# 16-head attention rebuilt: 64-row tile pairs, two-bank reads, weighting for two key tiles at a time

**Profiler page.** How to read it: one execution, slowest core, us unless ns; L and a number is a source line. 1 busy time by engine, 2 the same in 40 slices (tenths; PEclk the granted TensorE clock), 3 DMA queues, 4 the chain that set the end, 5 groups by cost and what they waited for, 6 DMA issues and landing times. The chain is left out here.

```text
span 1801.4 us, 39931 instructions
## 1 busy us (share of the span) xinstructions
PE 1663.4 (92%) x9512; PEld 726.8 (40%) x9653; DVE 1341.7 (74%) x2803; ACT 1061.4 (59%) x1767; POOL 153.3 (9%) x488
## 2 busy tenths in 40 slices
PE   7999995997777999999999999999999999999976
PEld 3686883445443333333333333333333333332224
DVE  5656556456998899799799889979979988992025
ACT  2221112225663777777777777777777777778961
POOL 0000003002223000000000000000000000000110
PEclk9999997998998999999999999999999999999985
DMA  8531100110000000000000000000000000000000
GB/s 261 191 147 74 73 1 27 32 42 24 23 9 17 0 0 0 1 0 0 0 0 0 0 0 0 0 0 0 0 0 0 0 0 1 0 0 1 0 0 12
DMA packets 31650, 42.22 MB, mean 23 GB/s; under 512 B 4469, under 2 KB 27834, under 8 KB 30714
## 3 DMA queue, kind: packets, MB, share of 16 engines
q1 hardware_dynamic: 31610, 41.69, 6.9%
HBM read 41.16 MB, written 0.52 MB: 23 GB/s over the span
## 5 line engine op out<-in xcount | busy, mean ns | idle before, releaser
L1566 ACT ACTIVATE x_probs<-banks 128x512 f32<-128x512 f32 (+1 forms) x1530 | 847.4, 629 | 283.9 <-PE banks L1457 235.0
L1614 DVE TENSOR_REDUCE x_cmax<-banks 128x401 f32 x1792 | 895.5, 567 | 101.7 <-PE banks L1443 99.9
L1443 PE MATMUL banks<-kT,qa 128*128 (+1 forms) x1792 | 544.2, 335 | 15.9 <-issue 9.5
L1457 PE MATMUL banks<-x_qb,kT 128*128 128x512 bf16 (+1 forms) x1515 | 549.7, 382 | 8.3 <-ACT x_probs L1566 6.3
L1471 PE MATMUL banks<-x_probs,x_vt 128*32 128x512 f32 (+1 forms) x3264 | 436.0, 604 | 1.1 <-ACT x_probs L1566 1.1
L1457 PEld LDWEIGHTS banks<-x_qb,kT 128*128 (+2 forms) x1632 | 154.0, 97 | 468.9 <-issue 314.8
L1443 PEld LDWEIGHTS banks<-kT,qa 128*128 (+1 forms) x1792 | 174.8, 98 | 178.7 <-issue 59.6
L1414 POOL COPY x_vt<-v_nat 128x36 f32 (+1 forms) x408 | 88.1, 217 | 1067.0 <-PE banks L1471 1066.5
L1214 DVE TENSOR_REDUCE cmax<-banks 128x512 f32 (+2 forms) x208 | 129.6, 665 | 13.5 <-PE banks L1058 12.5
L496 ACT ACTIVATE a_pr<-a_ms,a_nmax 128x6404 f32<-128x6404 f32 x8 | 45.1, 5641 | 148.4 <-DVE a_nmax L393 148.4
L326 PE MATMUL banks<-a_pT,a_ctx 128*128 128x128 f32 (+1 forms) x816 | 109.7, 278 | 4.7 <-DVE a_pT L420 4.7
(11 more groups left out here) (234 smaller groups left out, 918.9 us busy)
## 6 DMA issues: line engine op xcount, KB each, us to landing
a_ms<-in_fside_1xSxS_dram SPq DMA_DIRECT2D x6, 3202.0 KB, 10.5
a_ms<-in_fside_1xSxS_dram SPq DMA_DIRECT2D x10, 512.0 KB, 4.5
a_chunk<-in_ctx_dram SPq DMA_DIRECT2D x12, 256.0 KB, 3.8
p_chunk<-in_ctx_dram SPq DMA_DIRECT2D x12, 256.0 KB, 2.8
a_ms<-in_fside_1xSxS_dram SPq DMA_DIRECT2D x1, 1154.0 KB, 5.6
m_w<-in_L_ffn_w_gate_dram SPq DMA_DIRECT2D x16, 64.0 KB, 1.9
m_w<-in_L_ffn_w_up_dram SPq DMA_DIRECT2D x16, 64.0 KB, 2.0
m_w<-in_L_ffn_w_down_dram SPq DMA_DIRECT2D x16, 64.0 KB, 1.9
```

The costliest lines, as they stand in the source:

```text
L1443: pe.matmul(ps[MAXB + j % MB][:, 0:PN], qa_flat[:, bass.ds(row * P, P)], kT_flat[:, bass.ds((hg * 2 + half) * NK + min(j * PN, NK - PN), PN)],
L1457: pe.matmul(ps[banks[s % len(banks)]][0:rows, :], kT_flat[:, bass.ds((hg * 2 + h // 2) * NK + kt * P, rows)], qb[:, qh, h, :], start=True, ...
L1566: nc.scalar.activation(probs[0:rows, s % PB:s % PB + count, :], big[0:rows, bank:bank + count, :], ACT.Exp).then_inc(probs_ready, count)
L1614: nc.vector.tensor_reduce(cmax[:, bass.ds(row, 1), j:j + 1].rearrange("p r j -> p (r j)"), ps[MAXB + j % MB][:, 0:PN], AX_X, ALU.max).then ...
```

**Timings so far.**

| what | us |
|---|---|
| time, median of 3 runs (1805.63 to 1806.13) | 1805.76 |
| span of the profiled execution | 1801.4 |
| of it TensorE busy (92%) | 1663.4 |
| VectorE busy (74%) | 1341.7 |
| ScalarE busy (59%) | 1061.4 |
| the stage: the first maxima split at | 576.8 |
| the first unit's output copied out of its bank at | 731.3 |
| the last unit's maxima split at | 1628.9 |
| the last unit's output copied out of its bank at | 1737.6 |

**Computes.**

```python
qh = (q @ Wq.T + bq).reshape(B, Nq, H, D).transpose(0, 2, 1, 3)    # H = 16 heads, D = 8
kh = (k @ Wk.T + bk).reshape(B, Nkv, H, D).transpose(0, 2, 1, 3)   # Nkv = 6404 keys
vh = (v @ Wv.T + bv).reshape(B, Nkv, H, D).transpose(0, 2, 1, 3)
attn = jax.nn.softmax(jnp.einsum('bhqd,bhkd->bhqk', qh, kh) * D ** (-0.5), axis=-1)
out = jnp.einsum('bhqk,bhkd->bhqd', attn, vh).transpose(0, 2, 1, 3).reshape(B, Nq, C)
return out @ Wo.T + bo
```

**Modification.** The stage's function is written anew. Pieces and scores use 64 rows (`half_of`, `half`): the two heads of a pair stand in the lower and upper 64 partitions, and their matmuls go to two banks; queries are no longer padded. Pieces come in pairs, 104 pairs of 494 keys a unit, two pairs of banks in turn, and one reduction on VectorE reads two banks. Exps read two banks, then one (three at a time in the last unit, with six banks). V is read from where it lies (`vn`), so GpSimd copies no tiles of it any more. The weighting is issued for two key tiles at every second tile; there are 15 probability tiles for 12. The copies of turned queries, and of the output out of its bank, are ScalarE's, in one piece each; loops over units and tiles are written out. The core of the diff:

```diff
-    PIECES = 16
-    PN = -(-NK // PIECES)
-    MB = 4
-    SB, PB, VB = 3, 12, 3
+    UNITS = G * QH
+    TILES = HG * KT
+    PIECES = 13
+    PN = 494
+    PAIR_ROWS = ROWS // 2
+    PER_UNIT = PAIR_ROWS * PIECES
+    PB = 15
+    LEAD = 4
+    SCB, ACC = 4, 7
+    SB = 3
+    TURN_AT, OUT_AT = 10, 3
+    LAST_TURN = KT - 2
...
+        def pieces_before(u, kt):
+
+            beside = KT - LEAD
+            if u == 0:
+                return min(kt * PER_UNIT // beside, PER_UNIT + max(0, kt - beside) * PER_UNIT // KT)
+            at = u * PER_UNIT + (kt + LEAD) * PER_UNIT // KT
+            return min(at, (UNITS - 1) * PER_UNIT)
...
+        WIDE_BANKS = [0, 1, 2, 4, 5, 6]
+
+        def score_bank(u, n):
+            return WIDE_BANKS[n % 6] if u == UNITS - 1 else SCB + n % SB
...
+            def group_free():
+                k = issued[0]
+                if k >= 2:
+                    pe.wait_ge(piece_maxed, k - 1)
+                return 2 * (k % 2)
+
+            def piece():
...
+                bank = group_free()
...
+                at = min(j * PN, NK - PN)
+                for i in range(2):
+                    half = slice(SLOT * i, SLOT * i + SLOT)
+                    mm = pe.matmul(ps[bank + i][:, 0:PN], qm[v % 2][half, pair, t * P:(t + 1) * P],
+                                   kT[half, (v // 2) * 2 + pair, at:at + PN], start=True, stop=True)
+                mm.then_inc(piece_ready, 1)
...
+            def score(u, n):
+                kt, h = divmod(n, HG)
+                hg = u // QH
+                if u == UNITS - 1:
...
+                elif n % SB == 0:
+                    if u > 0 or n > 0:
+                        pe.wait_ge(probs_ready, u * TILES + n - 1)
+                elif n % SB == 2:
+                    if u > 0 or n > SB:
+                        pe.wait_ge(probs_ready, u * TILES + n - 2)
+                half = half_of(h)
+                rows = tile_rows(kt)
+                pe.matmul(ps[score_bank(u, n)][0:rows, :], kT[half, hg * 2 + h // 2, kt * P:kt * P + rows],
+                          qb[half, u % 2, h // 2, :], start=True, stop=True).then_inc(scores_ready, 1)
+
+            def weigh(u, kt):
+                hg = u // QH
+                rows = tile_rows(kt)
+                pe.wait_ge(probs_ready, u * TILES + (kt + 1) * HG)
...
+                for h in range(HG):
+                    mm = pe.matmul(ps[ACC][32 * h:32 * h + HD + 1, :], vn[0:rows, kt, hg * HG + h, :],
+                                   probs[0:rows, (u * TILES + kt * HG + h) % PB, :], start=kt == 0, stop=kt == KT - 1,
+                                   skip_group_check=True)
+                mm.then_inc(pv_done, HG)
...
+            for u in range(UNITS):
+                for kt in range(KT):
...
+                    first, last = pieces_before(u, kt), pieces_before(u, kt + 1)
+                    score(u, kt * HG)
+                    score(u, kt * HG + 1)
+                    pieces_until((first + last) // 2)
+                    score(u, kt * HG + 2)
+                    score(u, kt * HG + 3)
+                    pieces_until(last)
+                    if kt % 2 == 1:
+                        if kt > 1:
+                            weigh(u, kt - 2)
+                        weigh(u, kt - 1)
+                    elif kt == 0 and u > 0:
+                        weigh(u - 1, KT - 2)
+                        weigh(u - 1, KT - 1)
+                    if kt == TURN_AT and u + 2 < UNITS:
+                        turn_for_maxima(u + 2)
+                    if kt == OUT_AT and u > 0:
+                        turn_output(u - 1)
+                    if kt == LAST_TURN and u + 1 < UNITS:
+                        turn_for_scores(u + 1)
...
+            def exp(u, n, count):
+                rows = tile_rows(n // HG)
+                act.wait_ge(scores_ready, u * TILES + n + count)
...
+                bank = score_bank(u, n)
+                at = (u * TILES + n) % PB
+                nc.scalar.activation(probs[0:rows, at:at + count, :], big[0:rows, bank:bank + count, :],
                                      ACT.Exp).then_inc(probs_ready, count)
...
+                    count = SB - n % SB if wide else 2 if n % SB == 0 else 1
...
+                    if u > 0 and n - count < 5 <= n:
+                        keep_output(u - 1)
+                    if u + 2 < UNITS and n - count < TURN_AT * HG + 5 <= n:
+                        keep_queries(qm[u % 2][:, :, :], turned_bank(u, TURN_AT), qm_turned, u + 2, qm_kept)
+                    if u + 1 < UNITS and n - count < LAST_TURN * HG + 5 <= n:
+                        keep_queries(qb[:, (u + 1) % 2, :, :], turned_bank(u, LAST_TURN), qb_turned, u + 2, qb_kept)
...
+                nc.vector.tensor_reduce(cmax[:, first:first + QT + 1:QT, j:j + 1].rearrange("p r j -> p (r j)"),
+                                        big[:, bank:bank + 2, 0:PN], AX_X, ALU.max).then_inc(piece_maxed, 1)
```

More of the change, by code:

```diff
@@ L1342, in cross_attention_1 @@
 def cross_attention_1(nc, g, a):
+    G = HEADS // HG
     QH = S // BANK
-    PIECES = 16
-    PN = -(-NK // PIECES)
-    MB = 4
-    STEPS = HG * KT
-    SB, PB, VB = 3, 12, 3
[L1354 to L1361, removed]
+    UNITS = G * QH
[10 more added lines that the diff above has]
+    LAST_TURN = KT - 2
+    assert PIECES * PN >= NK and PN % 2 == 0 and TILES % SB == 0 and PB % SB == 0
     with ExitStack() as ctx:
@@ L1369, in sem @@
             return ctx.enter_context(nc.semaphore(name))
-        qb = sb("x_qb", [P, QH, HG, BANK], BF16)
+        qb = sb("x_qb", [P, 2, HG // 2, BANK], BF16)
+        qm = [g["qa"][:, 0:HG // 2, :], sb("x_qm", [P, HG // 2, BANK], BF16)]
         probs = sb("x_probs", [P, PB, BANK])
-        vt = sb("x_vt", [P, VB, HG, 32])
-        cmax = sb("x_cmax", [P, ROWS, PIECES])
+        cmax = g["cmax0"]
         nmax = sb("x_nmax", [P, ROWS])
         mleft = sb("x_mleft", [P, ROWS])
-        oT = sb("x_oT", [P, BANK])
+        oT = g["qa"][:, HG // 2:HG, :].rearrange("p a q -> p (a q)").bitcast(F32)
         rtotal = sb("x_rtotal", [P, QT, HG])
         ps, big = g["ps"], g["big"]
-        kT, vn, qn, on, qa = g["kT"], g["vn"], g["qn"], g["on"], g["qa"]
+        kT, vn, qn, on = g["kT"], g["vn"], g["qn"], g["on"]
         ident, identb = g["ident"], g["identb"]
[L1382 to L1386, removed]
+        acc_zeroed, bo_added = sem("x_acc_zeroed"), sem("x_bo_added")
+        qm_turned, qm_kept, qb_turned, qb_kept = sem("x_qmt"), sem("x_qmk"), sem("x_qbt"), sem("x_qbk")
         piece_ready, piece_maxed, max_split = sem("x_piece"), sem("x_maxed"), sem("x_max_split")
         scores_ready, probs_ready, pv_done = sem("x_scores"), sem("x_probs_ready"), sem("x_pv")
-        v_ready, oT_kept, o_turned, o_done = sem("x_v"), sem("x_oT_kept"), sem("x_o_turned"), sem("x_o_done")
+        oT_kept, o_turned, o_done = sem("x_oT_kept"), sem("x_o_turned"), sem("x_o_done")
         dve_step = sem("x_dve_step")
-        pe_passed, pool_passed = sem("x_pe_passed"), sem("x_pool_passed")
         block = ctx.enter_context(nc.Block())
@@ L1396, in tile_rows, with half_of, last_piece_of @@
             return P if kt < KF else KR
+        def half_of(h):
+            return slice(SLOT * (h % 2), SLOT * (h % 2) + SLOT)
+        def pieces_before(u, kt):
[4 more added lines that the diff above has]
+            return min(at, (UNITS - 1) * PER_UNIT)
+        def last_piece_of(v):
+            return (v * PER_UNIT - 1) if v > 0 else -1
+        WIDE_BANKS = [0, 1, 2, 4, 5, 6]
+        def score_bank(u, n):
+            return WIDE_BANKS[n % 6] if u == UNITS - 1 else SCB + n % SB
         @block.sync
@@ L1403, in _ @@
         def _(pool):
[L1404 to L1428, removed]
             pool.wait_ge(g["last"].loaded, 16 * g["last"].LOADS)
@@ L1435, in _ @@
         def _(pe):
[L1436 to L1526, removed]
-                weigh(u, KT - 2, KT - 2, banks)
-                if with_next:
-                    wait_alone(pe, max_split, next_u + 1, pe_passed)
-                    turn_queries(pe, qn, identb, next_u, ps[MAXB], qb_turned)
-                weigh(u, KT - 1, KT - 1, banks, KR)
-                if after is not None:
-                    turn_queries(pe, qn, identb, after, ps[MAXB + 2], qa_turned)
@@ new lines, in _, with turn @@
+            issued = [0]
+            freed = [None]
+            def turn(u, bank, done):
+                for pair in range(HG // 2):
+                    for t in range(QT):
+                        at = (u * QT + t) * HG + 2 * pair
+                        mm = pe.transpose(bank.bitcast(BF16)[:, (pair * QT + t) * P:(pair * QT + t + 1) * P],
+                                          qn[:, at:at + 2, :].rearrange("p h r -> p (h r)"), identb[:, :])
+                mm.then_inc(done, 1)
+            def group_free():
[3 more added lines that the diff above has]
+                return 2 * (k % 2)
@@ new lines, in piece @@
+            def piece():
+                k = issued[0]
```

(220 more changed lines are left out.)

3 lines of the change are left out of this document (1 added, 2 removed).

**Forecast.** The prediction took TensorE's queue, busy 96.97 of 100 us, to set the pace before the change, then slower turns through three score banks: 1806 + 71 + 20 + 10 = 1907 us; predicted 1905 us, range 1735 to 1965.

**After the run.** New time over old: 1.0936, so slower.

The changed kernel takes 1974.77 us (median of 4 runs, 1972.33 to 1976.67) against 1805.7 us before: 1.0936 times as long, 95% interval 1.0920 to 1.0951. The direction was forecast; the size was not, and the time lies above the range.

The account below looks back on a forecast made before the run.

Parts of the forecast that it names:

- The turn of a bank pair: Score banks, first seven units: score to exp 0.54 us, two-bank exp 1.02, next score 0.2; 1.76 us for three scores.
- 6.2 us per two key tiles against 5.8 before: First seven units: about 4.3 us for eight scores plus about 1.9 us of weighting, 6.2 us against 5.8.
- the 71 us: Forecast loss from slower key tiles: seven units of 51 tiles lose 178 x 0.4 = 71 us.
- the sum: Whole kernel: 1806 us before, plus 71 for key tiles, 20 for copies and 10 for the last unit, 1907 us.
- The copies among the exps: Query and output copies stand among the exps and pieces wait for them: 3 us more per unit, 20 us.
- The last unit: Last unit, with three banks per exp: loses perhaps 10 us.
- The weighting for two tiles outlasts the exps in flight: Weighting of two key tiles holds TensorE about 1.9 us, in which ScalarE runs out of scores.
- VectorE is not the limit, and TensorE has less to do: 104 two-bank reductions per unit, at most 1.21 us each, stay under 130 us; paired 64-row matmuls take work from TensorE.

**Why the forecast was right in direction and too small.**

**The main cause: exps of two banks in a ring of three.** The forecast was 1905 us, between 1735 and 1965. The kernel went from 1805.7 to 1974.77 us because one exp now reads two score banks while the scores have three in all. With exps of one bank put back in seven of the eight units, and all else as changed, it took 1809.44 us: 165 of the 169 us were gone. The width alone is not to blame: in its last unit the kernel before read two banks with each exp as well, but with six banks for the scores, and ScalarE was busy 103 of that unit's 109 us.

The cost comes in two ways. At full clock the turn through the banks holds the pace down, and the gaps that it leaves on TensorE bring TensorE's clock down as well. Counted in the traces of the first seven units, from weighting to weighting, over the turns in which the granted clock stayed at 1.00 and no copy of queries or output stood among the exps (twice one tile's mean where each tile is weighted by itself, as before the change):

| kernel | two key tiles at full clock, mean us | granted clock over seven units | unit, mean us |
|---|---|---|---|
| before | 5.78 | 1.00 | 150.3 |
| changed | 5.97 | 0.89 | 170.1 |
| changed, exps of one bank | 5.52 | 0.97 | 146.4 |
| changed, weighting at every tile | 5.92 | 0.97 | 155.2 |
| changed, both of these | 5.28 | 0.99 | 137.5 |
| changed, some pieces computed three times | 6.24 | 0.96 | 165.6 |

By the same count, exps of one bank gave back about 80 us in turns at full clock and about 70 us in turns in which the clock had fallen; the rest of the 165 lies in turns with copies.

**The turn of a bank pair: right in kind, too long.** The forecast added up 0.54 us from score to exp, 1.02 us of exp and 0.2 us to the next score, 1.76 us for three scores. In the trace it is 1.55 and 1.58 us.

**"6.2 us per two key tiles against 5.8 before": right in sign, half as large.** At full clock it was 5.97 against 5.78. Over the seven units that is about 34 us of the 71 us that the forecast had here.

**The step that failed: the sum had no term for TensorE's clock.** It priced the weighting at 1.9 us throughout, from rows in which TensorE was 97% busy and the granted clock 1.00. The change itself makes the gaps after which the clock falls: near 1007 us in the trace, where TensorE had worked 0.87 us of the last 2.5, the granted clock went from 2.4 to 1.2 GHz, and the next weighting took 3.00 us where it otherwise takes 1.90. Over 500 us the granted clock was 0.89; with two levels, 1.00 and 0.50, that is 22% of the time at the lower one. In the seven units, 82 turns of two key tiles without a copy had the lower clock for a part and took 6.91 us in the mean instead of 5.97. That makes an estimate of 77 us, the largest part of the 139 us by which the seven units grew. A run bears this out. Computing some pieces three times, about 0.4 us more work per key tile, raised the clock to 0.96 and left 11 such turns of the 82; the added work slowed the turns at full clock from 5.97 to 6.24 us, and still the kernel became 35 us faster, 1939.41 us. So the clock's fall costs at least 35 us. The Trainium skill (TensorE: Matmul & The Clock Gate, section A second HAM failure mode: psum-queue depth-cycling) tells of a kernel that cycles through PSUM banks, in which short idle times of TensorE let its clock swing between the two levels. The trace agrees: 1.00 and 0.50 by turns, and none of the gaps ahead of the fall near 1007 us was as long as 1 us.

**The copies among the exps: right in sign.** The forecast had 3 us a unit, 20 us. The 18 spans from weighting to weighting that hold a copy cost about 53 us above the pace at full clock, against 22 us for the 6 such spans of the kernel before: 31 us more. All 18 had the lower clock for a part, so this is the price of copies and clock together.

**The last unit: right in sign, mis-sized.** The forecast had 10 us more; it was 36 (108.7 to 144.6 us). With exps of one bank in that unit alone it took 118.0 us, and the kernel 1948.51. An exp of 1450 ns over three banks frees all three at once, and the weighting has to wait for it too.

**How near the sum came, and luck.** Without the 77 us of the clock, the measured parts are about 34, 31 and 36 us, 101 in all, and the forecast had 71, 20 and 10, also 101. That the two sums are equal is luck: the first part was half of what was forecast, the others larger, and the clock has a share in the last two. (By this count the seven units grew by 34 + 77 + 31 = 142 us, against the 139 read from their bounds.)

**The weighting for two tiles outlasts the exps in flight: right, but dear only through the clock.** A block of 1.90 us leaves ScalarE without scores: in one stretch near 1004 us it sat idle for 2.68 us, through the weighting. With the weighting at every tile, alone, the kernel took 1869.67 us, 105 us less, although at full clock two key tiles gained only 0.05 us, about 8 us in all; the rest lies in turns with a fallen clock or a copy. With exps of one bank, the weighting at every tile took two key tiles from 5.52 to 5.28 us and the kernel from 1809.44 to 1747.98 us. The two gains of 165 and 105 us overlap, 227 us together, since each alone brings most of the clock back (0.97).

**VectorE is not the limit, and TensorE has less to do: right.** Scores in pairs took 0.39 us for two, the wide reductions 1.18 us each, and all engines are busy for less time than before. The Trainium skill (TensorEngine Tiling (Array Packing), section PSUM Bottleneck) says that after a fourfold speedup of TensorE the copying out of PSUM may become the bottleneck. The trace agrees in part, at a factor of two: TensorE does wait for PSUM to be read, but for the turn of the banks and not for ScalarE's work, since ScalarE is busy 61 of 100 us.

**What stays open.** The parts above are counted from one trace of each kernel. Within the 18 spans with a copy nothing separates the copy from the clock, and the copies were not tried by themselves. Why the clock fell after some gaps and not after others of the same length is not shown. And 9 us of the last unit's 36 have no cause shown.

**What to carry to other kernels.**

A wider read of PSUM hands its banks back together and late, and here it saved ScalarE nothing: four exps of two, one, two and one banks took 3.10 us, 0.52 us a bank, where eight of one bank each took 4.03 us, 0.50 a bank. So, before widening a read, add up the turn of one bank (matmul to reader, reader, reader to matmul) and compare it with the reader's own rate. A longer block on an in-order queue is free only while the other engine has as much work in flight as the block lasts. And when a change takes work from TensorE, its granted clock has to be in the sum: the time per matmul read from a busy stretch holds only while the stretch stays busy.

**What the runs showed of the hardware that was not expected.**

Adding work to TensorE made the kernel faster: 1974.77 to 1939.41 us, with the granted clock up from 0.89 to 0.96. In the fall that was looked at, none of the gaps ahead of it reached 1 us (0.95 and 0.71 us were the longest), and the same two gaps 18 us earlier were followed by no fall. Splitting a block of sixteen matmuls on four column tiles (1.90 us) into two blocks of eight (1.05 us each) costs only 0.2 us.
